# Attention: where y is multiplied by its reciprocal root, on GpSimd or on ScalarE

**Trace summary.** The page is one execution under the profiler, slowest core; times in us unless marked ns, Lnnn a source line. Parts: engine busy times, 40 slices in busy tenths (PEclk is TensorE's granted clock), DMA queues, the critical chain, the costliest instruction groups (busy, mean ns, idle before and its releaser), DMA issues. The chain is left out here.

```text
span 2227.4 us, 34082 instructions
## 1 busy us (share of the span) xinstructions
PE 1487.2 (67%) x9576; PEld 1101.8 (49%) x9576; DVE 1441.5 (65%) x3169; ACT 1000.5 (45%) x2480; POOL 713.1 (32%) x704
## 2 busy tenths in 40 slices
PE   2387711873687704572578888888888888874572
PEld 2387610332577603572545555555555555544562
DVE  4744455656644365643368888888888888883642
ACT  4155413324255413341455555555555555553341
POOL 1277740000477710473012222222222222220473
PEclk9599965876699955796589999999999999995697
DMA  4011132001011121013000000000000000001013
GB/s 163 12 47 45 45 90 93 0 3 38 26 46 45 45 78 38 29 43 98 5 1 1 1 1 1 1 1 1 1 1 1 1 1 1 1 1 38 27 43 90
DMA packets 66675, 67.02 MB, mean 30 GB/s; under 512 B 10805, under 2 KB 57939, under 8 KB 66304
## 3 DMA queue, kind: packets, MB, share of 16 engines
q1 hardware_dynamic: 51680, 28.98, 4.6%
q0 software_dynamic: 14592, 27.17, 4.4%
q10 hardware_dynamic: 288, 9.47, 1.0%
HBM read 42.64 MB, written 25.17 MB: 30 GB/s over the span
## 5 line engine op out<-in xcount | busy, mean ns | idle before, releaser
L708 ACT ACTIVATE m_hid<-m_h_ps,m_wb 128x128 f32<-128x128 f32 x896 | 256.4, 369 | 153.4 <-PE m_h_ps L738 153.2
L626 POOL DMA_INDIRECT m_xg<-xn_rows,m_row_ix x224 | 243.2, 1086 | 227.1 <-DVE m_row_ix L680 110.5
L664 DVE COPY m_wb<-l_experts 128x1156 f32 x224 | 183.2, 819 | 181.2 <-DVE m_ys L676 169.2
L1442 ACT ACTIVATE pa_a<-pa_a 128x1024 f32<-128x1024 f32 (+1 forms) x192 | 168.6, 909 | 269.1 <-DVE pa_a L1347 269.1
L631 POOL DMA_INDIRECT y_rows<-m_ys,m_back_ix x224 | 240.3, 1073 | 68.3 <-issue 46.9
L738 PE MATMUL m_h_ps<-m_xg_t,m_wb 128*128 128x128 f32 x1792 | 254.3, 286 | 0.1
L746 PE MATMUL m_y_ps<-m_wb,m_hid 128*128 128x128 f32 x1792 | 240.1, 278 | 1.4 <-ACT m_hid L708 1.4
L1421 POOL TENSOR_TENSOR pa_y_rstd<-pa_sq_sum,pa_head_eps 128x8 f32<-128x8 f32 x64 | 13.6, 212 | 693.7 <-DVE pa_sq_sum L1387 693.7
L738 PEld LDWEIGHTS m_h_ps<-m_xg_t,m_wb 128*128 128x128 f32 x1792 | 224.7, 197 | 6.2 <-issue 2.8
L746 PEld LDWEIGHTS m_y_ps<-m_wb,m_hid 128*128 128x128 f32 x1792 | 221.4, 194 | 2.1 <-ACT m_hid L708 2.1
L1560 PE MATMUL pa_s_ps<-pa_q_t,pa_k_t 64*128 64x512 f32 (+3 forms) x1024 | 191.3, 470 | 22.7 <-DVE pa_top_row L1367 22.0
(11 more groups left out here) (228 smaller groups left out, 2838.9 us busy)
## 6 DMA issues: line engine op xcount, KB each, us to landing
m_yl<-y_rows SPq DMA_DIRECT2D x48, 256.0 KB, 3.3
l_experts<-in_l_experts_dram ACTq DMA_DIRECT2D x2, 4624.0 KB, 14.6
xn_rows<-m_xn SPq DMA_DIRECT2D x32, 256.0 KB, 2.3
m_xg<-xn_rows,m_row_ix POOLq DMA_INDIRECT x224, 2.6
y_rows<-m_ys,m_back_ix POOLq DMA_INDIRECT x224, 2.3
out_dram<-stream SPq DMA_DIRECT2D x1, 2048.0 KB, 8.7
pa_w_group<-in_w_group_dram SPq DMA_DIRECT2D x1, 768.0 KB, 6.0
pa_w_proj<-in_w_proj_dram SPq DMA_DIRECT2D x1, 512.0 KB, 6.0
```

The costliest lines, as they stand in the source:

```text
L626: pool.indirect_dma_start(xg[u][:, :], None, net.xn_rows, bass.IndirectOffsetOnAxis(ap=row_ix[u][:, :], axis=0)).then_inc(gathered[u], 16)
L664: c["w_ready"].by(dve.tensor_copy(wb[r][:, :], flat(experts.weights[:, bass.ds(e, 1), :])))
L708: last = act.activation(hid[r % 2][:, k, :], h_ps[r % 2][:, k, :], ACT.Gelu, bias=wb[r % W_RING][:, B1_AT + k:B1_AT + k + 1])
L1442: c[f"squared_{part}"].by(act.activation(cols, cols, ACT.Square))
```

**Starting point.**

| what | value |
|---|---|
| time, median of 3 (lowest, highest) | 2227.06 us (2222.42, 2230.25) |
| profiled execution: its time, its span | 2229.08 us, 2227.4 us |
| busy in the span: PE, DVE, ACT, POOL | 67%, 65%, 45%, 32% |
| L1428 POOL, y times its root, 128x512 | 1160 ns mean |
| L1423 POOL, power, 128x8 | 1637 ns mean |
| L1336 DVE, rope addition, 128x512 | 1096 ns mean |
| L1456 ACT, decay, 128x384, 128x256, 128x128 | 572, 465, 367 ns mean |

**Reference program.**

```python
s = jnp.einsum('bthd,bshd->bhts', q, k) * scale
logits = DEG * jnp.log(jnp.abs(s) + 1e-30) + log_G[:, :, :, None] - log_G[:, :, None, :]
...
a = jnp.exp(logits - m)
...
num = jnp.einsum('bhts,bshd->bthd', a, v)
den = jnp.sum(a, axis=-1).transpose(0, 2, 1)
y = num / (den[..., None] + 1e-06)
mu = jnp.mean(y, axis=-1, keepdims=True)
var = jnp.mean((y - mu) ** 2, axis=-1, keepdims=True)
y = (y - mu) / jnp.sqrt(var + 1e-09) * ln_w
return y.reshape(B, T, hq * d) @ w_proj
```

**Patch.** GpSimd no longer multiplies y. ScalarE does it with eight activations of 128x64, one for each tile and query head, each with a column of `y_rstd` as its scale. They stand in ScalarE's order behind the copy of o and ahead of the diagonal part of the next head's decay. GpSimd keeps the epsilon and the power.

```diff
                     c["rstd_ready"].by(pool.tensor_tensor(y_rstd[:, :], y_rstd[:, :], minus_half[:, :], ALU.pow))
 
-                def normalise(h):
-                    c["rstd_ready"].wait(pool, h + 1)
-                    both = y[h % 2][:, :, :, :].rearrange("p t u d -> p (t u) d")
-                    c["y_ready"].by(pool.tensor_tensor(both, both, y_rstd[:, :].unsqueeze(2).broadcast_to([P, TB * RATIO, HD]),
-                                                       ALU.mult))
-
                 for h in range(heads):
                     norm_factor(h)
-                    normalise(h)
...
+                def normalise(h):
+                    c["rstd_ready"].wait(act, h + 1)
+                    for t in range(TB):
+                        for u in range(RATIO):
+                            k = t * RATIO + u
+                            last = act.activation(y[h % 2][:, t, u, :], y[h % 2][:, t, u, :], ACT.Copy,
+                                                  scale=y_rstd[:, k:k + 1])
+                    c["y_ready"].by(last)
...
                     keep_o(h)
+                    if h >= 1:
+                        normalise(h - 1)
                     if h + 1 < heads:
                         decay_diagonal(h + 1)
                         keep_qk(h + 1)
                     if h >= 1:
                         keep_y(h - 1)
                 square_y(heads - 1)
+                normalise(heads - 1)
                 keep_y(heads - 1)
```

**Estimate beforehand.** The prediction took a ring of waits, with no engine full, to bound attention. Eight activations ahead of the diagonal decay delay the turn of the largest by 0.95 and 0.35 us, 1.30 x 32 = 42 us: 2268 us, range 2234 to 2300.

**Effect.** The edit cost 0.73% of the run time.

The kernel became slower: 2240.67 us, median of 5 runs (2239.07 to 2245.81), against 2224.6 us for the kernel before over 5 runs (2219.06 to 2230.25). The ratio is 1.0073, with a 95% interval of 1.0052 to 1.0095. The profiled execution has a span of 2238.7 us.

A forecast was written before the change was run, and what follows sets the result against it.

The forecast's parts named there:

- That slower was likely: Whole kernel: slower was given a chance of 0.81, same 0.09, faster 0.10.
- a ring of waits: In attention no engine is full; each head is a ring of waits among TensorE, VectorE and ScalarE.
- the turn of y: TensorE, per head: starts 0.05 us after the diagonal decay, takes 0.47 us, then the turn of the largest scores starts.
- VectorE's relief would disappear in a longer wait: VectorE in attention: ending the collision offers up to 0.85 us a head, but the saving is lost to waiting.
- 42 us forecast: Attention: the turn of the largest starts 0.95 and 0.35 us later, 1.30 x 32 pairs of heads.
- the price of an activation: ScalarE ahead of the diagonal decay: 0.28 us taken for each of eight activations, 2.25 us a head.
- The 64 columns: ScalarE's new activations: 64 columns fewer than the 128-column rows save 0.05 us each.
- The dearer of the two rows: ScalarE: 128x128 activations from SBUF with scale and bias, 0.39 us from start to start, giving 0.34 at 64 columns.
- The cheaper row: ScalarE: decay activations of 128 columns with bias alone, about 0.26 us apart, giving 0.21 at 64 columns.
- The other side: Activations every 0.18 us: the ring gains 0.45 us in one head, loses 0.15 in the other; near 2217 us; faster 0.10.

**Why the prediction was right in its direction and wrong in its size.**

**The main cause.** The kernel became slower by 0.7% because the eight activations stand ahead of the diagonal decay in ScalarE's order. The decay holds back TensorE's turn of y, which, in TensorE's order, holds back the turn of the largest scores that VectorE waits for. VectorE's wait for the turned scores rose from 78.4 to 143.3 us, 64.9 us more, while its work fell by 47.9 us; attention, from its first reduction of the largest scores to the last, went from 859.2 to 877.3 us. With the same activations moved behind the copies of q and k, and the turn of y behind the next head's first scores, both together, the kernel took 2180.59 us instead of 2240.67. Shortening the stretch ahead of the decay by 0.73 us a head, with every order kept, took 46.9 us off attention.

**That slower was likely: right, by the mechanism named.** The kernel is slower by 0.73% (0.52 to 0.95), clear of the noise but small. The prediction followed a ring of waits rather than the share of busy time, and named the turn of y as the step that would become late. After the change the turn of the largest came 1.24 and 0.82 us behind the maxima that had released it before.

**That VectorE's relief would disappear in a longer wait: right.** VectorE's lengthened addition went from 1.36 us back to 0.69 in one head and from 1.53 to 0.69 in the next. Where VectorE set the pace this was worth 51 us: the kernel before with the multiplication left out took 2172.13 us against 2223.24. In the changed kernel it was worth next to nothing: with GpSimd's multiplication put back on a spare tile that nobody reads attention took 878.6 us instead of 877.3. (The whole kernel took 2246.47 us against 2240.67; what the rest of that difference is stays open.) The Trainium skill, page "SBUF — State Buffer", section "Who interferes with whom", says that a VectorE instruction with two SBUF inputs contends with a GpSimd instruction that reads SBUF. The rows agree: the lengthened additions read two SBUF tiles, 0.68 to 0.69 us alone and 1.36 and 1.53 us beside the multiplication.

**The size, 42 us forecast and 16 measured: wrong, in the main by one term.** The failed step is the price of an activation. The prediction took 0.28 us from start to start, near the middle between 0.21 us, from the decay activations, and 0.34 us, from activations with a scale and a bias. Eight took 2.01 us and one alone 0.34, so it measured (2.01 - 0.34) / 7 = 0.239 us. The error of 0.041 us, times eight activations, two heads and 32 pairs (the heads alternate between two forms), is 21 us, which leaves 21 us of the forecast. The turn of y was slightly cheaper than forecast too: it began 0.07 us after the decay and the turn of the largest 0.39 us after that, where the prediction had 0.05 and 0.47. That is 4 us more and leaves 17, and attention grew by 18.1. Per head, from one squaring of scores to the next, the forecast was 0.95 and 0.35 us more; the trace has 14.44 to 15.00 us and 12.91 to 12.90 us, so 0.56 and -0.01.

**Why the price was too high.** The 64 columns were sized rightly: with four activations of 128 columns in place of the eight one took 0.292 us, 0.053 us more than one of 64. The dearer of the two rows was too far off. It has a scale and a bias from SBUF, and took (3.19 - 0.478) / 7 = 0.387 us at 128 columns; with a scale alone it is 0.292, so 0.095 us less. The cheaper row was nearer, but it was too low: the decay activations have a bias column alone and read PSUM, and took (1.14 - 0.38) / 3 = 0.253 us at 128 columns, 0.039 us less than the new ones, which read SBUF. How much of the two differences is the bias and the memory stays open: the function differs as well (Identity in the dearer row, Exp in the cheaper, Copy in the new one), and no run separates them. The Trainium skill, page "ScalarE: Activation LUTs", section "What ACT_TABLE_LOAD costs", gives 186 ns plus 0.833 ns a column, about 93 ns for each operand of one value per partition, and an overlap of about 93 ns between neighbours. By it 64 columns with one such operand come to an estimate of 239 ns from start to start, and 128 columns with two to 386; the traces show 0.239 and 0.387 us. For the decay activations the same rule gives an estimate of 293 ns; the trace shows 0.253 us, and there the measurement decides.

**The other side.** The prediction's way to a gain needed an activation every 0.18 us. At 0.239 one head of a pair lost 0.56 us and the other stood still. By these numbers a pair breaks even when its sixteen activations are 0.55 us shorter together, at an estimate of 0.205 us each: just below the 0.21 us of the cheaper row. With the stretch cut by 0.73 us a head, by four activations of 128 columns that scale both query heads with one factor, the kernel took 2195.58 us and was faster than before.

**What to carry to other kernels.**

When work moves to an engine with idle time, look at what stands behind it in that engine's order, and follow that to the next engine; work that nobody waits for soon belongs behind what the ring needs, on both engines. A collision that ends on an engine is worth its microseconds only while that engine sets the pace: here, for the same collision, 51 us of the kernel's time or 1.3 us of attention's. Price a new instruction from a row that is like it in function, operands and memory: at 128 columns the two rows used here lay 0.095 us above and 0.039 us below the 0.292 us of the new kind.

**What was not expected of the hardware.**

The length of a collision depends on which engine came first. Rows of the kernel before, from one head and the next:

```profile
1505.76 1.04 POOL L1428 TENSOR_TENSOR pa_y<-pa_y,pa_y_rstd 128x512 f32<-128x512 f32 x1
...
1506.00 1.36 DVE L1334 TENSOR_TENSOR pa_qk<-pa_rope_a,pa_rope_b 128x512 f32<-128x512 f32 x1
...
1518.72 0.69 DVE L1334 TENSOR_TENSOR pa_qk<-pa_rope_a,pa_rope_b 128x512 f32<-128x512 f32 x1
...
1519.04 1.28 POOL L1428 TENSOR_TENSOR pa_y<-pa_y,pa_y_rstd 128x512 f32<-128x512 f32 x1
```

When GpSimd's multiplication started 0.24 us ahead of VectorE's addition it took 1.04 us and the addition 1.36; when it started during the addition before, it took 1.28 us and the next addition, which started at 1519.33, 1.53. In both heads the lengthened addition ended 0.54 to 0.56 us after the multiplication, as if it had waited for the multiplication's end. The same pairs of numbers appeared when the multiplication worked on a spare tile that no other engine touches, so the tile is not what they contend for.
